# Query and key stacks interleaved by dimension and loaded three units ahead, between the denominators' stores and their gather

**Profile.** One profiled execution on the slowest core, in us unless ns is written; L12 is line 12 of the kernel. 1 busy time (PEld: TensorE's weight loads), 2 busy tenths in 40 slices (PEclk: granted clock), 3 DMA queues, 4 the chain that ended last, 5 costly groups with the idle time before them and its releaser, 6 DMA issues. The chain is left out here.

```text
span 1345.9 us, 16068 instructions
## 1 busy us (share of the span) xinstructions
PE 1115.3 (83%) x4802; PEld 445.5 (33%) x4802; DVE 1034.6 (77%) x1564; ACT 667.1 (50%) x783; POOL 539.9 (40%) x407
## 2 busy tenths in 40 slices
PE   4985399978988899982899996699999999269676
PEld 2543022222222222211444443344444443134232
DVE  5787698866877787713999995588888887767898
ACT  1655057755767676781566664111000000486896
POOL 5766421423344234442011101587888886000021
PEclk8997679998999999996999999899999999589889
DMA  8798967765677656414111010111111110000011
GB/s 310 260 338 301 132 113 136 115 116 94 145 129 115 118 117 135 100 47 169 48 47 47 31 47 7 45 63 57 55 61 62 63 63 31 1 0 0 0 63 63
DMA packets 84275, 129.34 MB, mean 96 GB/s; under 512 B 13544, under 2 KB 53864, under 8 KB 83696
## 3 DMA queue, kind: packets, MB, share of 16 engines
q1 hardware_dynamic: 84224, 128.72, 39.2%
HBM read 104.44 MB, written 21.89 MB: 94 GB/s over the span
## 5 line engine op out<-in xcount | busy, mean ns | idle before, releaser
L814 DVE TENSOR_REDUCE mneg<-ps_m 128x1 f32<-128x512 f32 x512 | 321.9, 682 | 91.5 <-PE ps_m L728 90.8
L1358 PE MATMUL ps_y<-kv,toeplitz_sb 128*128 128x512 f32 x640 | 279.4, 595 | 10.0 <-POOL kv L1270 10.0
L696 ACT ACTIVATE probs<-ps_s 128x1024 f32<-128x1024 f32 x256 | 250.0, 1023 | 52.5 <-PE ps_s L749 52.3
L728 PE MATMUL ps_m<-k_stack,q_stack 128*128 128x512 bf16 x512 | 187.0, 406 | 59.3 <-DMA k_stack<-mask_k 55.3
L1358 PEld LDWEIGHTS ps_y<-kv,toeplitz_sb 128*128 128x128 f32 x640 | 121.0, 191 | 156.3 <-issue 156.3
L749 PE MATMUL ps_s<-q_stack,k_stack 128*128 128x512 bf16 x512 | 155.7, 388 | 11.7 <-ACT probs L696 11.2
L759 PE MATMUL ps_o<-probs,v_all 128*17 128x512 f32 x1024 | 139.5, 618 | 0.4 <-ACT probs L696 0.4
L1270 POOL TENSOR_TENSOR kv<-vT,ctxT_sb 128x2048 f32<-128x2048 f32 x32 | 118.7, 3710 | 39.1 <-PE ps_y L1358 32.4
L993 PE MATMUL ps_g<-w,xT_f 128*128 128x512 bf16 x512 | 120.1, 383 | 7.0 <-DVE h_f L1140 6.3
L644 POOL TENSOR_TENSOR inv_all<-inv_all,mb_b 128x512 f32<-128x512 f32 x16 | 20.4, 1274 | 252.2 <-DMA inv_all<-inv_rows 252.2
L1424 DVE TENSOR_TENSOR z<-ps_y,ctxT_sb 128x1024 f32<-128x1024 f32 x64 | 77.9, 1217 | 47.1 <-PE ps_y L1358 47.1
(11 more groups left out here) (163 smaller groups left out, 1649.7 us busy)
## 6 DMA issues: line engine op xcount, KB each, us to landing
w_sweep<-in_w SPq DMA_DIRECT2D x8, 1536.0 KB, 10.1
q_stack<-q_parts SPq DMA_DIRECT2D x96, 128.0 KB
k_stack<-k_parts SPq DMA_DIRECT2D x96, 128.0 KB
w_sweep<-in_w SPq DMA_DIRECT2D x16, 768.0 KB, 6.3
w_sweep<-in_w SPq DMA_DIRECT2D x16, 512.0 KB, 3.4
toeplitz_sb<-in_toeplitz SPq DMA_DIRECT2D x32, 256.0 KB, 2.6
w_f<-in_w SPq DMA_DIRECT2D x32, 256.0 KB, 2.9
k_parts<-qk_part SPq DMA_DIRECT2D x24, 256.0 KB, 7.5
```

The source lines that it names most:

```text
L696: nc.scalar.activation(pr[:, k % 2, 2 * slot:2 * slot + 2, :], S[:, 2 * slot:2 * slot + 2, :], ACT.Exp).then_inc(exp_done, 1)
L728: nc.tensor.matmul(M[:, bank(j), :], Q[:, slot, hd, tc * P:(tc + 1) * P], K[:, slot, hd, :], start=True, stop=True).then_inc(max_mm, 1)
L814: nc.vector.tensor_reduce(mneg[:, h, tile % LT, tile // LT:tile // LT + 1], M[:, bank(j), :], AX.X, ALU.max, negate=True).then_inc(max_red, 1)
L1358: mm = nc.tensor.matmul(Y[:, q % 3, l2, :], T[:, g % 2, (lt - m) * P:(lt - m + 1) * P], kv[:, g % 2, m, :], start=(m == 0), stop=(m == lt))
```

**Timings so far.**

| what | before |
|---|---|
| time, median of 3 (lowest to highest) | 1348.16 us (1347.45 to 1355.43) |
| the profiled execution | 1347.74 us, span 1345.9 us |
| TensorE matmuls busy | 1115.3 us (83%) |
| VectorE busy | 1034.6 us (77%) |
| ScalarE busy | 667.1 us (50%) |
| GpSimd busy | 539.9 us (40%) |
| mean granted TensorE clock | 0.926 |
| moved by DMA | 129.34 MB in 84275 packets, 53864 of them under 2 KB |

**Computes.**

```python
x = x + jnp.tanh(g_xattn[0]) * _L0_xattn_ref(_layernorm(x, axis=-1), ctx_2048, mask, mask, Wq, bq, Wk, bk, Wv, bv)

# _L0_xattn_ref
q = jnp.einsum('oc,bct->bot', Wq, target) + bq[None, :, None]
k = jnp.einsum('oc,bcs->bos', Wk, source) + bk[None, :, None]
v = jnp.einsum('oc,bcs->bos', Wv, source) + bv[None, :, None]
q = q.reshape(b, HEADS, HEAD_DIM, t)      # k and v likewise
dot = jnp.einsum('bhdt,bhds->bhts', q, k) / math.sqrt(HEAD_DIM)
mask = target_mask[:, :, :, None] * source_mask[:, :, None, :]
dot = mask * dot - (1.0 - mask) * NEG
amap = jax.nn.softmax(dot, axis=-1) * mask
out = jnp.einsum('bhts,bhds->bhdt', amap, v)
```

**Modification.** Row j of dimension d in a stack moves from partition 16j + d to partition 7d + j; the seventh row of each group of seven holds a mask row, a row of the maximum or a constant, and the stack has 112 rows, where it had 128 with the lowest zeroed. The weights' columns are reordered on the host, so that the eight heads of one dimension lie next to each other in DRAM: a row of a stack is 8 KB there and in SBUF, where it was eight pieces of 1 KB. The mask tensors have 16 rows where they had 8. Unit 2 is loaded before the loop, and unit u + 3 in unit u, after the stores of the denominators (`store_den`) and before their gather (`place_den`). The loop over the batches is unrolled on SyncE.

```diff
--- before.py
+++ after.py
@@ -26,9 +26,10 @@
 Q_PART = (0, 0, 1, 1, 0, 2)
 K_PART = (0, 1, 0, 1, 2, 0)
 BLOCKS = len(Q_PART)
-MASK_ROW = BLOCKS * HD
-MAX_ROW = MASK_ROW + BLOCKS
+STEP = BLOCKS + 1
+ROWS = STEP * HD
 EXTRA = BLOCKS + 2
+MAX_ROW = STEP * BLOCKS + BLOCKS
 
 
 def batch_loads(b, par):
@@ -224,9 +225,11 @@
                     store_values(b)
                     if b == 1:
                         sp.wait_ge(rows_ready, 2)
-                        sp.dma_start(core.mask_q, rows8[:, 0]).then_inc(rows_stored, 16)
-                        sp.dma_start(core.mask_k, rows8[:, 1]).then_inc(rows_stored, 16)
-                sp.wait_ge(rows_stored, 32)
+                        for side, dst in ((0, core.mask_q), (1, core.mask_k)):
+                            sp.dma_start(dst[:, 0:EXTRA], rows8[:, side]).then_inc(rows_stored, 16)
+                            for e in range(EXTRA, HD, 2):
+                                sp.dma_start(dst[:, e:e + 2], rows8[:, side, BLOCKS:EXTRA]).then_inc(rows_stored, 16)
+                sp.wait_ge(rows_stored, 2 * 16 * (1 + (HD - EXTRA) // 2))
                 for p in range(2):
                     sp.wait_ge(qk_stored[p], 96 * (B // 2))
                     sp.wait_ge(v_stored[p], 16 * (B // 2))
@@ -484,7 +487,6 @@
         wc_loaded = [sem(f"wc2_loaded{n}") for n in range(2)]
         w_rounded, w_clipped, w_ternary = sem("w_rounded"), sem("w_clipped"), sem("w_ternary")
         gate_ready, o_cleared = sem("gated_mask"), sem("o_cleared")
-        zeroed = [sem(f"zeroed{i}") for i in range(4)]
         qk_loaded = [sem(f"qk_loaded{i}") for i in range(4)]
         v_loaded = [sem(f"v_loaded{i}") for i in range(2)]
         m_placed = [sem(f"m_placed{i}") for i in range(2)]
@@ -523,17 +525,15 @@
 
             @block.sync
             def _(sp):
-                def load_unit(b, slot, h, fresh=False):
+                def load_unit(b, slot, h):
                     for blk in range(BLOCKS):
                         for dst, src, part in ((Q, core.q_parts, Q_PART[blk]), (K, core.k_parts, K_PART[blk])):
                             s = src[bass.ds(b, 1), part, h * P:(h + 1) * P, :]
-                            sp.dma_start(dst[blk * HD:(blk + 1) * HD, slot],
-                                         s.rearrange("a (h d) l -> d (a h) l", d=HD)).then_inc(qk_loaded[slot], 16)
-                    if fresh:
-                        sp.wait_ge(zeroed[slot], 2)
+                            sp.dma_start(dst[blk:ROWS:STEP, slot],
+                                         s.rearrange("a (d h) l -> d (a h) l", d=HD)).then_inc(qk_loaded[slot], 16)
                     for dst, src in ((Q, core.mask_q), (K, core.mask_k)):
-                        s = src[bass.ds(b, 1)].rearrange("a r l -> r a l").to_broadcast([EXTRA, UH, L])
-                        sp.dma_start(dst[MASK_ROW:MASK_ROW + EXTRA, slot], s).then_inc(qk_loaded[slot], 16)
+                        s = src[bass.ds(b, 1)].rearrange("a r l -> r a l").to_broadcast([HD, UH, L])
+                        sp.dma_start(dst[BLOCKS:ROWS:STEP, slot], s).then_inc(qk_loaded[slot], 16)
 
                 def load_batch(b, par):
                     sp.dma_start(V[:, par].rearrange("p a h d -> p (a h d)"),
@@ -547,23 +547,25 @@
 
                 def place_max(v, slot, h):
                     sp.wait_ge(mrow_ready, v + 1)
-                    sp.dma_start(Q[MAX_ROW:MAX_ROW + 2, slot], mrow[:]).then_inc(m_placed[h], 16)
-
-                load_unit(0, 0, 0, fresh=True)
-                load_unit(0, 1, 1, fresh=True)
+                    sp.dma_start(Q[MAX_ROW:MAX_ROW + STEP + 1:STEP, slot], mrow[:]).then_inc(m_placed[h], 16)
+
+                load_unit(0, 0, 0)
+                load_unit(0, 1, 1)
                 load_batch(0, 0)
                 load_weights(0, 0)
+                load_unit(1, 2, 0)
                 load_weights(1, 1)
-                sp.wait_ge(zeroed[2], 2)
-                sp.wait_ge(zeroed[3], 2)
                 place_max(0, 0, 0)
 
-                def gather_den(u, h, b):
+                def store_den(u, h):
 
                     sp.wait_ge(u_ready, 2 * u + 2)
                     rows = core.den_rows[h].rearrange("(g two) l -> two g l", two=2)
                     sp.dma_start(rows[0], num[HD:P:32, h, :]).then_inc(den_out[h], 16)
                     sp.dma_start(rows[1], odd[HD:P:32, h, :]).then_inc(den_out[h], 16)
+
+                def place_den(h, b):
+
                     sp.wait_ge(den_out[h], 32 * (b + 1))
                     sp.dma_start(den[:, h, :], core.den_rows[h].rearrange("q (s n) -> (q s) n", n=DW))\
                         .then_inc(den_placed[h], 16)
@@ -586,12 +588,14 @@
                 def batch(b, par, first, last):
                     for h in range(2):
                         u = 2 * b + h
-                        if not last:
-                            if not first:
-                                sp.wait_ge(scores_done, 2 * STEPS * (u - 1))
-                            load_unit(b + 1, 2 * (1 - par) + h, h)
                         if not (first and h == 0):
-                            gather_den(u - 1, 1 - h, b + h - 1)
+                            store_den(u - 1, 1 - h)
+                        if u + 3 < 2 * B:
+                            if u:
+                                sp.wait_ge(scores_done, 2 * STEPS * u)
+                            load_unit((u + 3) // 2, (u + 3) % 4, (u + 3) % 2)
+                        if not (first and h == 0):
+                            place_den(1 - h, b + h - 1)
                         if h == 1 and not last:
                             if not first:
                                 sp.wait_ge(pv_step, 2 * STEPS * b)
@@ -609,20 +613,16 @@
                             sp.wait_ge(w_ternary, 3 * u)
                             load_weights(u + 1, 1 - h)
                     if last:
-                        gather_den(u, h, b)
+                        store_den(u, h)
+                        place_den(h, b)
                         store_inv(u, h)
                         spread_inv(h, b)
 
-                over_batches(sp, batch)
+                for b in range(B):
+                    batch(b, b % 2, b == 0, b == B - 1)
 
             @block.gpsimd
             def _(pool):
-                for slot in (1, 3):
-                    nc.gpsimd.memset(Q[96:P, slot], 0.0).then_inc(zeroed[slot], 1)
-                    nc.gpsimd.memset(K[96:P, slot], 0.0).then_inc(zeroed[slot], 1)
-                pool.wait_ge(zeroed[1], 2)
-                pool.wait_ge(zeroed[3], 2)
-
                 def batch(b, par, first, last):
                     for h in range(2):
                         u = 2 * b + h
@@ -725,7 +725,8 @@
                         pe.wait_ge(max_red, n - 1)
                     elif not (same(v, 0) and tile < 3):
                         pe.wait_ge(max_red, n - 2)
-                    nc.tensor.matmul(M[:, bank(j), :], Q[:, slot, hd, tc * P:(tc + 1) * P], K[:, slot, hd, :],
+                    nc.tensor.matmul(M[:, bank(j), :], Q[0:ROWS, slot, hd, tc * P:(tc + 1) * P],
+                                     K[0:ROWS, slot, hd, :],
                                      start=True, stop=True).then_inc(max_mm, 1)
 
                 def turn_max(v, h, more):
@@ -746,8 +747,8 @@
                         pe.wait_ge(exp_done, 2 * n + pair - 1)
                     for g in (2 * pair, 2 * pair + 1):
                         hd = 2 * g + k // LT
-                        mm = nc.tensor.matmul(S[:, g, :], K[:, slot4, hd, (k % LT) * P:(k % LT + 1) * P],
-                                              Q[:, slot4, hd, :], start=True, stop=True)
+                        mm = nc.tensor.matmul(S[:, g, :], K[0:ROWS, slot4, hd, (k % LT) * P:(k % LT + 1) * P],
+                                              Q[0:ROWS, slot4, hd, :], start=True, stop=True)
                     mm.then_inc(scores_done, 1)
 
                 def pv(u, par, h, k):
@@ -832,9 +833,6 @@
                     dve.wait_ge(core.x_loaded[0], 16)
                     row_stats(core, u)
 
-                for slot in (0, 2):
-                    nc.vector.memset(Q[96:P, slot], 0.0).then_inc(zeroed[slot], 1)
-                    nc.vector.memset(K[96:P, slot], 0.0).then_inc(zeroed[slot], 1)
                 nc.vector.memset(O[:], 0.0).then_inc(o_cleared, 1)
                 for tile in range(HALF):
                     reduce_tile(0, 0, tile, HALF + tile)
@@ -1773,8 +1771,8 @@
     core.v_rows = nc.dram_tensor("v_rows", (B, P, LT * HEADS * (HD + 1)), F32, kind="Internal").ap()
     core.den_rows = nc.dram_tensor("den_rows", (2, UH, L), F32, kind="Internal").ap()
     core.inv_rows = nc.dram_tensor("inv_rows", (2, UH, L), F32, kind="Internal").ap()
-    core.mask_q = nc.dram_tensor("mask_q", (B, EXTRA, L), BF16, kind="Internal").ap()
-    core.mask_k = nc.dram_tensor("mask_k", (B, EXTRA, L), BF16, kind="Internal").ap()
+    core.mask_q = nc.dram_tensor("mask_q", (B, HD, L), BF16, kind="Internal").ap()
```

(9 more changed lines are left out.)

**Effect.** Change in run time: -2.9%.

| what | before | after |
|---|---|---|
| time, median | 1349.37 us (1347.45 to 1355.43, 4 runs) | 1310.86 us (1309.96 to 1313.0, 4 runs) |
| ratio | | 0.9709, 95% interval 0.9676 to 0.9743 |
| the profiled execution | 1347.74 us, span 1345.9 us | 1313.0 us, span 1311.2 us |
| matmuls busy | 1115.3 us | 1113.1 us |
| mean granted TensorE clock | 0.926 | 0.925 |

The account below looks back on a forecast made before the run. It took the attention stage's matmuls of the maxima to be held by slow stack loads (55.3 us of waits). Units 35 + first load 6 - mask stores 2 = 39 us saved, giving 1309 us, 8 times in 10 between 1293 and 1336.

Parts of the forecast that it names:

- rows of 8 KB make the load fast: Stack loads in the attention stage: pieces of 1 KB becoming rows of 8 KB cut a load from 18 to about 10 us.
- sent a unit earlier, the wait goes: Attention units: each stack load sent a unit earlier, so the 33.6 us of matmul waits within the units should go.
- The warning: Denominators' gather behind a whole load: if that still takes 18 us, inverse late, units 28 us or more, 1358 us.
- The term of the units: Between rows of maxima: 24.7 us a unit where it was 27.4, 13 x 2.7 = 35 us saved.
- The zeroing was off the path: Zeroing of unused stack rows: it and its waits were off the path; no term in the sum for removing it.
- The small terms: Ahead of the units: first load lands some 6 us sooner; doubled mask rows' stores to DRAM add perhaps 2 us.

**Why the forecast number held, and which steps behind it did not.**

1309 us were forecast, with 1293 to 1336 as the range; 1310.86 us were measured. The total was right, and two of the causes named for it were wrong. That it held is luck in part: the load did become as short as forecast, but only because the same edit, for another reason than the one named, also spread the partitions.

**The main cause is that the partitions of each transfer were spread.** A stack is filled by transfers of 16 partitions. With the partitions next to each other they ran at 127 GB/s with the DMA engines busy throughout (148 to 158 us); with every other partition, and nothing else changed in the kernel before, at 198 GB/s, and that one line alone took the kernel to 0.9591 of its time (0.9567 to 0.9614). With the change's spacing of 7, but the old row order in DRAM and the old order of the work, it was 206 GB/s and 0.968; the whole change gave 211 GB/s and 0.9709. A stack load that takes 11 us (12.7 with every other partition) in place of 17 has landed before TensorE wants it and no longer holds up the small transfers behind it.

The Trainium skill, page "SBUF — State Buffer", section "Door 1: The DMA port swizzle", gives a rule by which the partition number picks one of 16 ports: by it 16 neighbouring partitions reach 4 ports, 16 every other one 8, and 16 that stand 7 apart 14 or 15. It states 104 GB/s for partitions 0 to 15. The traces agree in the order: 127 GB/s on neighbouring partitions (all transfers of the window together), 198 on every other one, 206 to 217 on those 7 apart. The last step is small for nearly twice the ports; there the DMA share was 0.7, so something else had become the limit. Whether the ports are the whole mechanism no run here shows; that spreading the partitions is what does it, they do.

**The step "rows of 8 KB make the load fast" failed.** The stack load was forecast to fall from 18 to about 10 us because its rows grew from pieces of 1 KB, and the first one did fall: from its first issue to the first matmul it took 149.7 - 138.9 = 10.8 us, against 154.1 - 137.6 = 16.5 before. But with the long rows alone it took 154.6 - 137.3 = 17.3 us, and the kernel 1.0017 of its time (0.998 to 1.0053). With pieces of 1 KB and the spread partitions it took 11.0 us, and the kernel 0.968 (0.9657 to 0.9704). The forecast compared the load with a weight load of like size that lands in 10 us, and put the difference down to the row's length; it did not see that the weight load goes to 128 partitions and each stack transfer to 16. (Nor did the rows grow "on both sides": in SBUF a stack row was one stretch of 8 KB before too, `[P, 4, UH, L]` in bf16; only the side in DRAM changed.) The Trainium skill, page "DMA: Bandwidth & Descriptors", section "Specifications", puts the least transfer for full rate at 512 bytes: by that, pieces of 1 KB had nothing to gain, and the run with long rows alone agrees.

**The step "sent a unit earlier, the wait goes" failed as a cause.** Each stack load was to be sent three units ahead of its use in place of two, and TensorE's waits for it within the units, 33.6 us, to go by that. They did go, but they go as well with the new stacks and the loads still two units ahead: 1309.54 us, a ratio of 0.9655 (0.9609 to 0.97). With the old stacks, loading three units ahead between the denominators' stores and their gather cost 3.5%, since the gather and the row of maxima then queue behind a long load. With the load back in front of the stores it gained nothing: 1.0037 (1.0009 to 1.0066).

**The warning was right in its mechanism and too mild in its size.** It said that a load that stays at 18 us, standing ahead of the denominators' gather, would keep VectorE waiting for the denominators and make units of 28 us, 1358 us in all. In the whole change the load was short and nothing of this came. With the old stacks it came just so: VectorE waited 65.8 us for denominators in 12 places, a unit took 29.8 us, and the kernel took 1403.44 us; at the start TensorE also waited 19.6 us for a row of maxima behind the extra load, which the warning left out.

**The term of the units had the right sum for a wrong reason.** 24.7 us a unit were forecast and 24.8 measured, 13 of them giving 33.0 us in place of 35. (A unit is eight heads of one batch, from one row of maxima to the next.) The forecast put what exceeds 23.8 us down to statistics, inverses and small transfers. In fact the units without a standstill average near 23.9 us, and two take 30.2 and 29.9, because VectorE stands 5.0 and 3.0 us early in them and TensorE's clock falls after. Without these two places the change would be worth some 12 us more, an estimate from 30.2 + 29.9 - 2 x 23.9. The kernel before with only every other partition filled had no such place: its 13 units took 309.7 us against 322.7, and those are 13 of the 17 us by which its span is shorter than that of the whole change. Most of the rest lies ahead of the units: its first load was issued 4.0 us sooner than in the whole change.

**"The zeroing was off the path" is in doubt.** The three kernels without the memsets that zeroed the unused stack rows (the whole change, the same with the old order of work, and that one with pieces of 1 KB) have these standstills of VectorE, 3 to 5 us with nothing to wait for in the profile; the five with the memsets, which were four instructions more on VectorE, have none. They stand where the engine's loop over the batches starts anew, 101 us apart, which is four units. The same three kernels also share the stacks of 112 rows and the mask tensors of 16 rows, so the memsets are not singled out. What they change, if they do it, whether the place of the loop's code or the time at which it is wanted, was not tried; it stays open. The Trainium skill, page "Runtime: NRT & Kernel Launch", section "Instruction fetch mechanics", says that a taken branch out of the window of code at hand forces a fetch before execution goes on. The traces fit: from 140 to 560 us the instruction queue q14 moved 19 or 20 packets in the three kernels with standstills and 8 or 9 in the five without, and 2 or 3 of them fall at each standstill (322 to 330 and 420 to 432 us). Which engine q14 serves the profile does not say.

**The small terms.** The first load was to save 6 us: the first matmul came 4.4 us sooner (149.7 for 154.1), and so did the first row of maxima (172.8 for 177.3), but at the third only 2.5 us were left. The new order lost them: with the new stacks and the old order of work the third row still came 5.7 us sooner than before (218.3 for 224.0). About 1 us of that lies in the second row's unit (24.10 us for 23.05), where TensorE was granted 0.70 from 180 to 185 us in the whole change and 1.00 with the old order; the rest was not traced. The mask rows' longer stores were to cost 2 us: the first load was issued 1.3 us later than before in the change, but with the same stores and the new stacks alone 0.2 us sooner, so no cost is seen. The stretch ahead of the first load varies by more than this: with only every other partition filled, and the stores of before, it was 2.75 us shorter.

**What to carry to other kernels.**

Where a transfer fills few partitions, choose them apart, and look at the DMA share beside the rate: 1.14 at 127 GB/s (148 to 158 us of the kernel before), where the loads that followed in the same trace, those of the weights to 128 partitions among them, moved 359 GB/s at 0.97 (168 to 173 us), says that the engines are held up by something other than the bytes. Put right the time that a transfer takes before its place in the queue: what stands behind a long load in one queue is late by all of it, and with a short load either order will do (1309.54 us with the old one, 1310.86 with the new). And after a gain, look at the spacing of the units one by one, since a few of 30 us among those of 24 do not show in a mean.

**What the runs showed of the hardware that was not expected.**

- Spread partitions are dearer to issue. A stack transfer of 128 KB takes SyncE 0.43 us with neighbouring partitions and 0.59 to 0.60 with partitions 2 or 7 apart, whatever the length of the pieces. One about every 0.63 us is 131 KB / 0.63 us = 208 GB/s, which is about what the windows show with partitions 7 apart (206 to 217, at a DMA share of 0.7): there the issue is probably the limit, and that may be why 7 apart gave little more than 2 apart. With 2 apart the share is 0.99 at 198 GB/s, so the issue isn't shown to be the limit.
- Eight pieces of 1 KB and one of 8 KB cost the same here: 21504 packets fewer left the rate at 118 GB/s, where it had been 127, and the first load at 17.3 us, where it had been 16.5.
- A standstill of VectorE of 5 us, behind which TensorE stood 4.3 us, was followed by a granted clock of 0.67 on average over 10 us; the unit took about 6 us more in all.
